# Twelve softmax tables and twelve buffers of each load in place of six in an attention edge stage

### What does this kernel compute?

```python
msg_s = (s_n @ Ws_src)[src] + (s_n @ Ws_dst)[dst]
...
a = jnp.sum(a * alpha_dot, axis=-1, keepdims=True)
amax = jax.ops.segment_max(a, dst, num_segments=n)
ex = jnp.exp(a - amax[dst])
den = jax.ops.segment_sum(ex, dst, num_segments=n)
alpha = ex / (den[dst] + 1e-16)
...
agg = jax.ops.segment_sum(alpha * h, dst, num_segments=n)
```

### What was edited?

The one constant that counts tables, buffers and the unrolling of the edge stage goes from 6 to 12. The number of tables, the buffers `rbf`, `keys`, `at`, `yt`, `srow` and `crow` and their semaphores, the tiles of one loop turn, and the stores and loads of tables in the two node stages all follow it; the distances between the pipeline's stages (2, 3, 4 and 5 tiles) stay.

```diff
-SM_TABLES = 6
+SM_TABLES = 12
```

### Where does the old version spend its time?

The page is one execution under the profiler, slowest core; times in us unless marked ns, Lnnn a source line. Parts: engine busy times, 40 slices in busy tenths (PEclk is TensorE's granted clock), DMA queues, the critical chain, the costliest instruction groups (busy, mean ns, idle before and its releaser), DMA issues. The chain is left out here.

```text
span 25091.9 us, 467566 instructions
## 1 busy us (share of the span) xinstructions
PE 19402.1 (77%) x102170; PEld 14557.2 (58%) x102170; DVE 19097.6 (76%) x58214; ACT 12563.5 (50%) x42770; POOL 12885.7 (51%) x13907
## 2 busy tenths in 40 slices
PE   1466566665799889888888888884777798777799
PEld 1222222222677777777777777773555687555588
DVE  8333588887787887888888888887777688777688
ACT  0233344443577777777777777772333322333322
POOL 2777656665444444444444454442777400777500
PEclk5677788888988998999999999996999999999999
DMA  1466555555322222222222222223222200222200
GB/s 35 135 171 171 143 111 112 111 111 107 123 74 74 76 77 75 76 77 77 76 77 77 77 77 77 76 77 90 61 61 61 42 6 16 61 61 61 47 6 6
DMA packets 1776894, 1962.60 MB, mean 78 GB/s; under 512 B 754161, under 2 KB 1451745, under 8 KB 1776193
## 3 DMA queue, kind: packets, MB, share of 16 engines
q0 software_dynamic: 567456, 1314.26, 19.3%
q1 hardware_dynamic: 1209376, 647.65, 10.9%
HBM read 1399.54 MB, written 561.06 MB: 78 GB/s over the span
## 5 line engine op out<-in xcount | busy, mean ns | idle before, releaser
L1521 PE MATMUL e_sums<-e_feat,e_same 128*128 128x272 f32 x13824 | 3461.4, 405 | 1331.3 <-ACT e_feat L1542 1263.6
L1503 POOL DMA_INDIRECT e_rows<-x,e_take x3456 | 3605.3, 1043 | 1121.3 <-issue 1047.7
L1521 PEld LDWEIGHTS e_sums<-e_feat,e_same 128*128 128x128 f32 x13824 | 2607.0, 193 | 2185.4 <-issue 1566.0
L1049 PE MATMUL e_ps_m<-ident,e_m 128*128 128x128 f32 x12960 | 2202.6, 296 | 1075.1 <-ACT e_m L1122 1032.7
L581 PE MATMUL e_sums<-e_feat,e_same 128*128 128x480 f32 x3456 | 1958.1, 722 | 1320.3 <-DVE e_feat L649 1320.2
L565 POOL DMA_INDIRECT e_rows<-table,e_take x1728 | 1943.8, 1125 | 1291.0 <-issue 1242.1
L1049 PEld LDWEIGHTS e_ps_m<-ident,e_m 128*128 128x128 f32 x12960 | 1481.6, 150 | 1618.3 <-DVE e_m L1245 916.0
L1116 ACT ACTIVATE e_m<-e_th,e_yt 128x64 f32<-128x64 f32 x6480 | 2322.9, 430 | 180.8 <-issue 35.3
L1007 POOL DMA_INDIRECT e_srow<-src_table,e_at x1620 | 1630.5, 1006 | 1248.6 <-POOL e_at L1002 1107.4
L581 PEld LDWEIGHTS e_sums<-e_feat,e_same 128*128 128x128 f32 x3456 | 799.7, 243 | 2478.5 <-issue 2376.4
L1539 ACT ACTIVATE e_feat<-e_rows 128x640 f32<-128x640 f32 x864 | 636.7, 737 | 3048.8 <-DMA e_rows<-x,e_take 2990.4
(11 more groups left out here) (307 smaller groups left out, 53621.6 us busy)
## 6 DMA issues: line engine op xcount, KB each, us to landing
e_pay<-pay_rows SPq DMA_DIRECT2D x432, 470.0 KB, 3.7
order_keys<-key_row SPq DMA_DIRECT2D x810, 128.0 KB
e_keys<-key_row SPq DMA_DIRECT2D x1620, 64.0 KB
e_rows<-x,e_take POOLq DMA_INDIRECT x3456, 2.6
order_feat<-in_attr_T SPq DMA_DIRECT2D x810, 64.0 KB, 3.5
comb<-n_comb SPq DMA_DIRECT2D x300, 164.0 KB, 1.9
e_rows<-table,e_take POOLq DMA_INDIRECT x1728
pay_rows<-order_stage,order_put POOLq DMA_INDIRECT x1620
```

The source lines that it names most:

```text
L1049: ins = pe.transpose(ps[:, c * P:(c + 1) * P], m[t.j % 2][:, c * P:(c + 1) * P], g.ident[:, :])
L1503: pool.indirect_dma_start(out=rows[t.j][:, q, :], out_offset=None, in_=x, in_offset=bass.IndirectOffsetOnAxis(ap=take[t.j][:, q:q + 1], ax ...
L1521: ins = pe.matmul(sums[b][q // G][:, 512 * h:512 * h + HALF], same[b][:, q, :], feat[b][:, q, h * HALF:(h + 1) * HALF], start=q % G == 0, ...
```

### How long did it take before?

| what | value |
| --- | --- |
| median of 3 runs | 25086.39 us (25053.44 to 25136.48) |
| the profiled execution | 25093.55 us, span 25091.9 us, granted clock 0.896 |
| PE, DVE, ACT, POOL busy (share of the span) | 77%, 76%, 50%, 51% |
| edge stage of this layer, first and last gathered row used | 6550.0 and 17096.4 us |
| node stage before it, first and last table store issued | 6205.6 and 6532.0 us |
| node stage behind it, first and last table load issued | 17124.0 and 17446.6 us |
| steady part of the edge stage, 12000 to 15000 us | PE 90% busy, DVE 83%, ACT 75%, POOL 50%, clock 0.94 |

### What did the forecast say?

TensorE, ScalarE and VectorE were taken to pace the edge stage, gathers coming early enough. Terms -40 + 150 + 50 = +160 us, less a little hidden by wider slack, gave 25240 us, range 25130 to 25350.

### Did it help?

Run time went up by 2.6%.

The changed kernel takes 25738.04 us (median of 8 runs, 25710.11 to 25756.64), against 25089.13 us for the kernel before: a ratio of 1.0258, 95% interval 1.0246 to 1.0271. It is 649 us slower, four times the loss that was forecast.

A forecast was written before the change was run, and what follows sets the result against it.

The forecast's parts named there:

- the loop's gap: Edge stage, VectorE at each loop turn: half as many gaps, grown from 1.12 to about 1.9 us, gaining 40 us.
- The wait of GpSimd: Edge stage, GpSimd waiting 2922.5 us for table writes: the change removes it, but it is off the path.
- The node stage behind: Merge of twelve tables after the edge stage: about 3.0 us more for each of 50 blocks, +150 us.
- The node stage before: Stage ahead of the edge stage: 600 table blocks written in place of 300, 1 us a block, +50 us.

### Why was the prediction wrong?

It had the direction of the whole and missed the size: 25240 us forecast, with 25350 as the upper bound, 25738 measured. The direction came from the two node stages alone. For the edge stage between them the forecast was a gain of 40 us, and the stage lost 457 us (10546 to 11003 us).

**The step that failed: the loop's gap.** The prediction took the gap that VectorE has at each loop turn, 1.12 us, for register work alone, let it grow to 1.9 us with the longer list of counts, and made half as many gaps a gain of 40 us. The registers were even cheaper than that: six operations of 0.2 us in place of four. But with twelve tiles a turn the code of the loop had to be loaded again at nearly every one of 134 turns, a term that the sum did not have. At one turn of the changed kernel, near 12053 us, the queue of VectorE stood still for 4.2 us from the branch to the next instruction and that of ScalarE for 2.4 us, where VectorE's had taken 0.3 us; over all turns the medians are 4.1 and 2.6 us. VectorE's gap became 5.19 us, 695.9 us in all against 301.3 us. The queue that moves the engines' code carried 11.26 MB in place of 0.31 MB, 1336 packets of 8 KB more, ten for each turn, and in the edge stage it went from 4 packets to 1341.

**The main cause of the loss is that reload.** With turns of twelve tiles on all engines, but six tables and six buffers, the edge stage took 305 us more and the kernel 1.29% more, with the same 11.26 MB on the code queue. With turns of twelve on VectorE alone the stage lost 271 us, on ScalarE alone 145 us, each with 5.78 MB. With ten of everything the code queue was back at 0.35 MB, the gap at 1.40 us, and the stage 62 us shorter than before. So the reload, with what the lost wait adds to it (below), is most of what turns a change that costs 0.4% with ten into one that costs 2.6% with twelve; the two node stages differ by only 78 us between ten (131 us over the kernel before) and twelve (209 us). By the page "Runtime: NRT & Kernel Launch" of the Trainium skill, section "Instruction fetch mechanics", an engine's instruction memory is filled in blocks, TensorE's is four times as large as that of most others, and "A taken branch whose target isn't in the current 2-page window forces a DMA fetch of the target page before execution can continue". The traces agree: VectorE and ScalarE stand still after the branch while packets of code move, and TensorE, with the longest body, goes on after 0.2 us.

**How the gap becomes the stage's loss.** In this stage ScalarE waits for TensorE, TensorE for ScalarE, and VectorE for both, tile by tile, so that a stop of one soon stops the others. At that same turn VectorE stood for 5.39 us in all (its register work included), ScalarE's products came late, and TensorE waited 5.32 us for them. Over the stage the loss is about the sum of these stops: with the long turns alone VectorE's gaps grew by 343 us (301.3 to 644.7) and the stage by 305 us. TensorE comes out of the pause at its lower clock level: there it then ran its six matmuls of L1105 in 1.38 us in place of 0.78, and in the trace of the changed kernel the granted clock is 0.50 at the end of all 133 of its pauses of over 3 us. But this is not what the 305 us are made of. TensorE was busy for 9409 us of that stage in place of 9473, at a mean granted clock of 0.92 in place of 0.93: the kernel before is at the lower level for a part of the stage too.

**The wait of GpSimd was off the path, and taking it away gained next to nothing: right by itself, but not beside the reload.** GpSimd's 2922.5 us of waiting for a table write moved to another place, where it waits 3955.9 us for VectorE, and VectorE still waited only 5 us for a gathered row. With ten of everything and the wait gone, the edge stage gained 62 us; its loop gaps alone shrank by 75.5 us (301.3 less 225.8), so nothing clear of the spread of 31 us between two executions is left for the wait. (Ten with the wait kept was not run.) Together with the reload its absence costs, which the prediction had not seen: with twelve of everything and the wait put back, the stage took 10809 us, against 11003 us without it. Of those 195 us, 50 are VectorE's gaps, 4.82 us each with the wait and 5.19 us without. For the rest the traces show TensorE busy for 9500 us of the stage in place of 9365, at a mean granted clock of 0.91 in place of 0.93, for the same matmuls: its clock is at the lower level for 1965 us of the stage without the wait and for 1554 us with it. Why it is at the lower level more often stays open. For the longer gaps the trace has a hint. At the same turn GpSimd's gathers were issued at 12056.24 and 12057.56 us, inside the time in which VectorE's code was being loaded. Over all turns of the changed kernel the median time from VectorE's branch to its next instruction is 3.4 us in the 48 turns with no gather of table rows from 1 us before the branch's end to that instruction, and 4.1 us in the 69 turns with one; with the wait kept it is 3.5 us either way. That the gathers delay the load was not isolated. One link is ruled out: VectorE's first product with the edge's directions (L1203) took 494 ns without the wait and 455 with it, but it took 497 ns with ten of everything as well, in the fastest edge stage of all.

**The node stage behind: right.** The merge over twelve tables was put at 3.0 us more for each of 50 blocks, 150 us. Its two operations went from 1.18 and 1.96 us to 2.21 and 3.81 us, 2.9 us together, and the stage from 322.6 to 466.8 us, +144 us.

**The node stage before: right in kind, a little low.** It was put at +50 us and lost 64.5 us, from 326.4 to 390.9. The DMA share rose from 0.54 to 0.84 and the rate from 186 to 287 GB/s, and 0.84 of 391 us is as much DMA time as 1.0 of the 326 us before, which is what the prediction had worked out for today's pace. SyncE, which issues the stores, waited for new rows 41.2 us in place of 117.5; whether its queue or the transfers bound the stage is not shown. With twelve tables in the two node stages alone the kernel lost 226 us (1.0090, interval 1.0073 to 1.0107), so the forecast of 200 us for both comes close.

The sum: 457 us for the edge stage and 209 us for the two node stages by their traces make 666 us, where 649 were measured. Of the 457, 305 are the long turns by the run that had them alone. The 152 left over are a remainder; the run with the wait put back gives 195 us for the lost wait, so this split is good to some 40 us. (The 6.49 us a tile of the prediction is 6.51, 10546.4 us over 1620 tiles; nothing rests on it.)

What stays open is how long a body may be. The traces list 394 instructions a turn of twelve on VectorE and 298 on ScalarE, both loaded again, but 329 on VectorE and 249 on ScalarE in a turn of ten, neither loaded again, so one bound on the length for both engines does not explain it (298 against 329). That the place of the loop among the blocks of the page named above decides is possible and wasn't tried.

### What carries over to other kernels?

Before a constant that also sets the unrolling is raised, look at the gap at the loop's branch and at the traffic of the instruction queue: a body that outgrows what stays loaded pays some microseconds at every turn, on every engine whose queue shows it (here 4.1 us on VectorE and 2.6 us on ScalarE). Where more buffers are wanted, part the unrolling from their number, or stop at the largest number that leaves the instruction queue quiet. A wait of thousands of microseconds on an engine that no one waits for is no reserve, but taking it away can still cost where something else, here the load of code, falls into the same time. And what feeds and drains the extra tables is paid in the stages beside it, here 64.5 and 144 us.

### What was unexpected of the hardware?

- The step between turns of ten and of twelve tiles: 0.35 MB of code moved against 11.26 MB, and 1.40 us against 5.19 us a gap.
- The losses by the loads of two engines do not add up: 271 and 145 us alone, 305 us together.
- An idle wait can help: with GpSimd held back until its write of six tiles before had landed, the kernel that reloads its code took 25616.51 us (1.0195 times the kernel before, interval 1.0178 to 1.0212), and without that wait 1.0258 times (1.0246 to 1.0271).
- TensorE came out of each of 133 pauses of over 3 us at a granted clock of 0.50, and yet in the kernel with six tables and turns of twelve its busy time in the stage was not longer than before (9409 and 9473 us).
